# Similarity matmuls in neighbouring ticks, stage steps at the end of TensorE's tick

**Profile.** One profiled execution on the slowest core, in us unless ns is written; L12 is line 12 of the kernel. 1 busy time (PEld: TensorE's weight loads), 2 busy tenths in 40 slices (PEclk: granted clock), 3 DMA queues, 4 the chain that ended last, 5 costly groups with the idle time before them and its releaser, 6 DMA issues.

```text
span 2101.3 us, 27899 instructions
## 1 busy us (share of the span) xinstructions
PE 1659.5 (79%) x6978; PEld 584.6 (28%) x6978; DVE 1664.3 (79%) x8835; ACT 867.7 (41%) x1595; POOL 565.3 (27%) x1015
## 2 busy tenths in 40 slices
PE   2769998899998888888888887888877866866342
PEld 2422233233332223322233232322222222222111
DVE  3134735566679999989898999899889789899996
ACT  0001652455554545444454445454544352442211
POOL 4010010110212332323241423233232232234443
PEclk9995998799999999999999999999999796975555
DMA  1021120211211101202030202120200020000000
GB/s 41 20 56 30 27 41 26 46 33 54 47 26 51 43 15 22 55 27 41 1 77 16 51 1 46 36 51 21 46 6 26 1 46 6 26 1 10 1 11 10
DMA packets 35514, 62.64 MB, mean 30 GB/s; under 512 B 9652, under 2 KB 10520, under 8 KB 35352
## 3 DMA queue, kind: packets, MB, share of 16 engines
q1 hardware_dynamic: 35352, 60.87, 12.2%
HBM read 39.35 MB, written 20.97 MB: 29 GB/s over the span
## 4 chain that ended last, share of the span: by engine, by line
DVE 45%; PE 40%; issue 5%; ACT 4%; DMA 3%; SPq 2%; POOL 0%; POOLq 0%; ACTq 0%; DVEq 0%
DVE mx L862 13%; DVE simr L809 7%; PE PS L1099 7%; PE PS L1034 6%; PE PS L1052 6%; PE PS L1062 5%; DVE srt L814 5%; DVE srt L803 4%; DVE candr L841 3%; DVE candr L829 3%; DMA part_scratch<-parts 2%; PE PS L991 2%; DVE top L823 2%; DVE top L834 2%; PE PS L1109 1%
## 5 line engine op out<-in xcount | busy, mean ns | idle before, releaser
L862 DVE TENSOR_REDUCE mx<-PS 128x1 f32<-128x512 f32 x1024 | 665.4, 680 | 226.3 <-PE PS L1034 223.7
L653 ACT ACTIVATE P<-PS 128x512 f32<-128x512 f32 x1024 | 567.7, 593 | 384.7 <-PE PS L1052 380.6
L1034 PE MATMUL PS<-Ks,Qs 128*128 128x512 bf16 x1024 | 419.7, 413 | 113.6 <-DVE mx L862 81.8
L1052 PE MATMUL PS<-Qs,Ks 128*128 128x512 bf16 x1024 | 410.0, 407 | 30.3 <-ACT P L653 27.3
L1062 PE MATMUL PS<-P,vt 128*32 128x512 f32 x2048 | 294.3, 649 | 0.0
L991 PE MATMUL PS<-sim_w,TC 128*128 128x512 f32 x256 | 180.3, 794 | 94.9 <-ACT sim L617 94.1
L1052 PEld LDWEIGHTS PS<-Qs,Ks 128*128 128x128 bf16 x1024 | 104.2, 104 | 416.7 <-ACT P L653 260.9
L809 DVE MATCH_REPLACE8 simr<-srt,sim 128x64 f32<-128x64 f32 x1024 | 200.3, 208 | 0.0
L1034 PEld LDWEIGHTS PS<-Ks,Qs 128*128 128x128 bf16 x1024 | 102.2, 101 | 319.2 <-DVE mx L862 229.5
L1099 PE MATMUL PS<-Y,conv_t 65*64 65x512 f32 x576 | 151.9, 679 | 2.1 <-POOL Y L567 2.1
L814 DVE MAX8 srt<-simr 128x8 f32<-128x64 f32 x1024 | 139.2, 209 | 0.0
(11 more groups left out here) (159 smaller groups left out, 1902.1 us busy)
## 6 DMA issues: line engine op xcount, KB each, us to landing
part_scratch<-parts SPq DMA_DIRECT2D x48, 256.0 KB, 3.7
Qs<-part_scratch SPq DMA_DIRECT2D x96, 128.0 KB
Ks<-part_scratch SPq DMA_DIRECT2D x96, 128.0 KB
X<-in_x SPq DMA_DIRECT2D x8, 512.0 KB, 3.6
t_scratch<-T SPq DMA_DIRECT2D x8, 512.0 KB, 2.6
T_res<-t_scratch SPq DMA_DIRECT2D x8, 512.0 KB, 4.0
X_res<-in_x SPq DMA_DIRECT2D x8, 512.0 KB, 4.9
out_dram<-late SPq DMA_DIRECT2D x16, 256.0 KB, 2.0
```

What stands on the lines that cost most here:

```text
L653: act.activation(P[:, d % 2, n % HEADS, :], PS[:, ST[n % 2], :], ACT.Exp, scale=float(HD) ** -0.5).then_inc(p_ready, 1)
L862: dve.tensor_reduce(mx[:, half, it, h, kh:kh + 1], PS[:, MX[n % 2], :], AX.X, ALU.max).then_inc(mx_done, 1)
L1034: pe.matmul(PS[:, MX[n % 2], :], Qs[o % 2][:, h, q0:q0 + 128], Ks[o % 2][:, h, kh * HALF:(kh + 1) * HALF], start=True, stop=True).then_inc ...
L1052: pe.matmul(PS[:, ST[n % 2], :], Ks[s][:, h, 128 * c:128 * c + 128], half_of(Qs[s][:, h, :], half), start=True, stop=True).then_inc(st_rea ...
```

**Timings so far.**

| what | value |
|---|---|
| time, median of 3 runs (lowest to highest) | 2099.58 us (2091.43 to 2106.76) |
| time of the profiled execution | 2103.1 us |
| its span in the profile | 2101.3 us |
| PE busy | 1659.5 us, 79% |
| DVE busy | 1664.3 us, 79% |
| ACT busy | 867.7 us, 41% |
| POOL busy | 565.3 us, 27% |
| mean granted TensorE clock | 0.876 |
| row maxima (L862) on DVE | 1024 of 680 ns, 665.4 us |
| convolution matmuls (L1099) on PE | 576, 151.9 us |
| similarity matmuls (L991) on PE | 256, 180.3 us |

**Task.**

```python
# conv block
t = cbs(x, cv1_w, cv1_bn, 0)                       # 1x1 conv, batch norm, silu
ys = [t[:, :64], t[:, 64:]]
for i in range(2):
    yi = ys[-1]
    z = cbs(yi, m_cv1_w[i], m_cv1_bn[i], 1)        # 3x3 conv
    qkv = conv2d(z, m_qkv_w[i])                    # 4 heads of 16, 1024 positions
    logits = einsum('bhdi,bhdj->bhij', q, k + r) * 16 ** -0.5
    out = einsum('bhij,bhdj->bhdi', softmax(logits), v)
    ys.append(yi + silu(bn(conv2d(out, m_cv2_w[i]))))
x = x + cbs(concatenate(ys), cv2_w, cv2_bn, 0)
# retrieval layer, for each of 8192 tokens
sim = einsum('pbnhd,hkpd->pbnhk', x @ W_q, keys)   # 2 sides, 8 heads, 64 keys
sx, sy = top_k(sim[0], 16), top_k(sim[1], 16)
scores, pk_idx = top_k(sx[..., :, None] + sy[..., None, :], 16)
h = gelu(einsum('bnd,bnhkd->bnhk', x, down[pk_idx]))
t = t + einsum('bnhk,bnhkd->bnd', softmax(scores) * h, up[pk_idx])
```

**Change tried.** TensorE issued both similarity halves of a unit at pieces 0 and 1, often in one tick; now the tables SIMS_AT and HIDDEN_AT put them into two neighbouring ticks and the expert matmul (L1003) two ticks after the last unit's piece 0. ScalarE copies a half out in the next tick, behind two exponentials, where it did so at the end of pieces 1 and 2. A stage step's matmuls move on TensorE from behind the second score to behind the fourth, ahead of the weighing; ScalarE's part follows one tick later, and VectorE's part of the tick before moves from the start of the tick to its second turn. VectorE's product of the expert matmul moves from piece 3 to piece 4. The computation is the same.

```diff
--- before.py
+++ after.py
@@ -330,11 +330,20 @@
                 LAST_AT[tick] = (f, p)
                 if p in (2, 4):
                     OUT_AT[tick] = (f, p // 2 - 1)
-        FIRST_AT = {SORT_AT[0] - 2: 0, SORT_AT[0] - 1: 1}
 
         def last_before(tick, *steps):
 
             return sum(t < tick and p in steps for t, (f, p) in LAST_AT.items())
+
+        SIMS_AT = {SORT_AT[0] - 3: (0, 0), SORT_AT[0] - 2: (0, 1)}
+        HIDDEN_AT = {}
+        for tick, pieces in sorted(PIECE_AT.items()):
+            for u, p in pieces:
+                if p == 0 and u + 1 < ALL:
+                    assert tick not in SIMS_AT and tick + 1 not in SIMS_AT
+                    SIMS_AT[tick], SIMS_AT[tick + 1] = (u + 1, 0), (u + 1, 1)
+                if p == 0 and u < ALL and u % TILES == TILES - 1:
+                    HIDDEN_AT[tick + 2] = u // TILES
 
         TICKS = range(min(STAGE), max(max(PIECE_AT), max(LAST_AT)) + 1)
         STACK_READS = 16 * 2 * len(Q_PART) + 16
@@ -630,8 +639,6 @@
                     for to, of in ((e_all, cand[:, v % 3, :, :]), (e_rest, candr2[:, v % 2, :, :])):
                         act.activation(to[:, v % 2, :, :], of, ACT.Exp,
                                        scale=rstd2[v // TILES % 2][:, v % TILES:v % TILES + 1]).then_inc(e_ready, 1)
-                if p in (1, 2) and u + 1 < ALL:
-                    evacuate_sim(u + 1, p - 1)
 
             def last_piece(f, p):
                 if p in (1, 3):
@@ -717,21 +724,21 @@
                 for q, step in project_at(tick):
                     if step == 0:
                         take_pv(q)
+                if tick - 1 in SIMS_AT:
+                    evacuate_sim(*SIMS_AT[tick - 1])
+                if tick - 1 in STAGE:
+                    stage(tick - 1, *STAGE[tick - 1])
+                for d in attend_at(tick):
+                    exponential(HEADS * d + 2)
+                for d in attend_at(tick):
+                    exponential(HEADS * d + 3)
                 if tick - 1 in STAGE:
                     stage_late(tick - 1, *STAGE[tick - 1])
-                for d in attend_at(tick):
-                    exponential(HEADS * d + 2)
-                if tick in STAGE:
-                    stage(tick, *STAGE[tick])
-                for d in attend_at(tick):
-                    exponential(HEADS * d + 3)
                 for q in rows_at(tick):
                     max_rows(q)
                 for q, step in project_at(tick):
                     if step == 2:
                         projected(q)
-                if tick in FIRST_AT:
-                    evacuate_sim(0, FIRST_AT[tick])
                 for u, p in PIECE_AT.get(tick, ()):
                     piece(u, p)
                 if tick in LAST_AT:
@@ -787,7 +794,7 @@
 
             def piece(u, p, part):
                 rows = range(FH * part, FH * part + FH)
-                if u % TILES == TILES - 1 and p == 3 and u < ALL and part == 0:
+                if u % TILES == TILES - 1 and p == 4 and u < ALL and part == 0:
                     f = u // TILES
                     dve.wait_ge(h_ready, f + 1)
                     dve.wait_ge(rstd2_ready, f + 1)
@@ -943,8 +950,6 @@
                                              in1=PS[:, CH, :], op0=ALU.add, op1=ALU.mult).then_inc(t_ready, 1)
 
             for tick in TICKS:
-                if tick - 1 in STAGE:
-                    stage(tick - 1, *STAGE[tick - 1])
                 for q in rows_at(tick):
                     negated_parts(q)
                 pieces, tiles = PIECE_AT.get(tick, []), scores_at(tick)
@@ -954,6 +959,8 @@
                         row_max(n)
                     for u, p, part in steps[turn * len(steps) // 4:(turn + 1) * len(steps) // 4]:
                         piece(u, p, part)
+                    if turn == 1 and tick - 1 in STAGE:
+                        stage(tick - 1, *STAGE[tick - 1])
                     if turn == 1:
                         for q, step in project_at(tick):
                             normalise(q, step)
@@ -986,23 +993,18 @@
                 f, t = u // TILES, u % TILES
                 if u + half > 0:
                     pe.wait_ge(sim_in, 2 * u + half)
+                need(pe, hs_ready, (u - 1) // TILES)
                 if t + half == 0:
                     pe.wait_ge(tc_ready, 2 * (f + 1))
                 pe.matmul(PS[:, FFN, :], TC[f % 2][:, 128 * t:128 * t + 128], sim_w[:, half * HALF:(half + 1) * HALF],
                           start=True, stop=True).then_inc(sim_ready, 1)
 
-            def piece(u, p):
-                if u % TILES == 0 and p == 0:
-                    need(pe, hs_ready, u // TILES)
-                if p < 2 and u + 1 < ALL:
-                    sims(u + 1, p)
-                if u < ALL and u % TILES == TILES - 1 and p == 2:
-                    f = u // TILES
-                    pe.wait_ge(sim_in, 2 * min(u + 2, ALL))
-                    for t in range(TILES):
-                        last = pe.matmul(PS[:, FFN, NC * t:NC * t + NC], TC[f % 2][:, 128 * t:128 * t + 128], down_t[:, :],
-                                         start=True, stop=True)
-                    last.then_inc(h_ready, 1)
+            def hidden(f):
+                pe.wait_ge(sim_in, 2 * min(TILES * (f + 1) + 1, ALL))
+                for t in range(TILES):
+                    last = pe.matmul(PS[:, FFN, NC * t:NC * t + NC], TC[f % 2][:, 128 * t:128 * t + 128], down_t[:, :],
+                                     start=True, stop=True)
+                last.then_inc(h_ready, 1)
 
             def general_free(tick):
                 need(pe, nrow_ready, rows_taken(tick))
@@ -1171,7 +1173,7 @@
 
             for tick in TICKS:
                 lead, rest = shifted_at(tick)
-                pieces, tiles = PIECE_AT.get(tick, []), scores_at(tick)
+                tiles = scores_at(tick)
                 for n in lead:
                     shifted(n)
                 for n in rest[:1]:
@@ -1192,18 +1192,18 @@
                     shifted(n)
                 for n in tiles[2:3]:
                     scores(n)
-                if tick in FIRST_AT:
-                    sims(0, FIRST_AT[tick])
-                for u, p in pieces[:1]:
-                    piece(u, p)
+                if tick in HIDDEN_AT:
+                    hidden(HIDDEN_AT[tick])
+                if tick in SIMS_AT:
+                    sims(*SIMS_AT[tick])
                 for n in rest[3:]:
                     shifted(n)
                 for n in tiles[3:]:
                     scores(n)
+                if tick in STAGE:
+                    stage(tick, *STAGE[tick])
                 for d in attend_at(tick):
                     weigh(d)
-                for u, p in pieces[1:]:
-                    piece(u, p)
                 if tick in LAST_AT:
                     last_piece(tick, *LAST_AT[tick])
```

**Predicted.** VectorE was taken to bound the kernel from 600 to 1,500 us, busy 829 of 900 us. Terms: 2,100 - 30 (VectorE's score waits) - 10 (rest of span) + 10 (convolution) = 2,070 us, range 2,035 to 2,105 us.

**Effect.** Slower: a run takes 1.6% more time than it did.

| | before | after |
|---|---|---|
| time, median (lowest to highest) of 4 runs | 2096.25 us (2091.43 to 2106.76) | 2130.88 us (2118.99 to 2134.42) |
| span of the profiled execution | 2101.3 us | 2128.6 us |
| PE busy | 1659.5 us | 1670.9 us |
| DVE busy | 1664.3 us | 1656.4 us |
| mean granted TensorE clock | 0.876 | 0.873 |

The ratio is 1.0161, with a 95% interval of 1.0126 to 1.0196: the change made the kernel slower by 1.6%.

The account below looks back on a forecast made before the run.

Parts of the forecast that it names:

- The step that failed: TensorE's stage matmuls at tick's end: waits for VectorE's half of a stage step, 10.2 and 9.9 us among others, should shrink.
- The similarity term: TensorE between two similarity matmuls of one tick: its 22.6 us wait for ScalarE to empty the bank should nearly go.
- The convolution term: Before the next tick's first score: convolution half plus weighing, 4.51 + 1.06 us, outlast VectorE's remaining work; 10 us lost.
- My strongest way to the other side: Convolution plus weighing starve maximum and exponential 1 us more at each of 32 halves, nothing returns: 2,130 us; slower, chance 0.12.

Follow-up runs that it names:

- the similarity part alone: Kernel before plus similarity halves in neighbouring ticks, later expert matmul and ScalarE copies behind the second exponential; stage steps stay where they were: 2098.04 us, ratio 1.0015.

**Why the prediction was wrong.**

I forecast 2,070 us, faster by over 1%; the kernel took 2130.88 us against 2096.25 us, slower by 1.6%.

**The main cause.** The change moved VectorE's half of each stage step from the start of its tick into its second turn, behind two row maxima and half a piece of the sort, and that is what made the kernel slower. With that one call put back to the tick's start, and all the rest of the change kept, the kernel took 2053.26 us (ratio to before 0.9799, 0.9754 to 0.9844): 78 us less than with the whole change. With the call behind one maximum it took 2079.15 us, behind two 2096.72 us, behind two and half a piece of the sort 2130.88 us.

**The step that failed.** "A stage step at the tick's end has VectorE's answer to the one before from the second turn, so those waits should shrink too." I took the matmul's move by half a tick as slack and the second turn as early enough, and did not count that VectorE's answer moved back by about as much. The stage matmuls' waits were 102.4 us over the span before and 98.6 us after; with VectorE's call at the tick's start they were 16.6 us. In one step of the kernel after, the matmul of a finished image's mean stood 2.39 us for a residual that VectorE added behind 0.59 us of a maximum and 1.02 us of sort; with the call at the start of the tick the same matmul did not wait. The weighing and the next tick's shifted scores queue behind such a wait: ScalarE's exponential stood 6.02 us there. I had let VectorE get back some 30 of the 59.9 us that it waited for scores from 600 to 1,700 us; it waited 90.7 us.

These waits are not the whole of the 78 us. Against the kernel with VectorE's call at the start, the stage matmuls waited 82.0 us more over the span, but TensorE waited 41.9 us less for the maximum (110.1 against 152.0 us). And with the call behind one maximum the kernel lost the first 26 us while the stage matmuls waited 19.3 us, hardly more than 16.6; what that first step costs by is open.

**The clock.** From 1,440 to 1,460 us the granted clock was 1.00; around the end of that wait of 2.39 us it was 0.51 from 1,460 to 1,467 us, and a score matmul took 0.63 us, not 0.39. The Trainium skill, in "TensorE: Matmul & The Clock Gate", section "What's actually happening", says that a monitor sets the clock of the array by how busy TensorE has been recently; this fall fits it, but behind a wait of the same matmul and the same length at 1,018.1 us the clock stayed at 1.00. Between the whole change and the kernel with VectorE's call put back, the same 6,978 matmuls were busy for 1670.9 and 1604.4 us, at a mean granted clock of 0.873 and 0.900, so 66.5 of the 87.0 us between the two spans are shorter matmuls, and 20.5 us less idle time (the latter's profiled execution was 10 us under its median). I had priced waits by their length alone. That the stage matmuls' waits are what lowered the clock is not shown: with VectorE's call behind one maximum, TensorE spent 74 us more at the lower clock (1.2 GHz; 481 against 407 us) with 2.7 us more of them. Whether VectorE would have stood as long without the lower clock, no run separates either.

**The similarity term.** I expected the 22.6 us of waits for the emptied bank, from 600 to 1,700 us, to go, and time to come back for them. They went (94.1 to 55.9 us over the span), but with the similarity part alone the kernel took 2098.04 us, ratio 1.0015 (0.9989 to 1.0042): the waits for the exponential and for the maximum took their place, 15.2 to 31.4 us and 50.4 to 62.7 us on TensorE's side. Beside the moved stage steps the same part was worth 43 us (2173.56 us without it, 2130.88 us with it). In the profiles, the similarity part alone gained 20 us behind the 865th of the 1,024 score matmuls (606.5 against 626.8 us), where the waits for the emptied bank are longest (55.1 against 85.6 us), and lost 26 us between the start of the sort and there (900.2 against 874.2 us). There the exponential's and the maximum's waits grew, and TensorE was at the lower clock for 140 us, not 85. So the term was worth something where TensorE waited for the bank most, and not in the stretch from which I took it.

**The convolution term.** I added 10 us to the time for convolution and weighing standing together ahead of the next score. The traces show no such loss, but they are too coarse to exclude it: the pairs of ticks with the two convolution halves, the 13 that lie wholly between scores, took 238.9 us before and 237.3 us after, and 220.1 us with the similarity part alone, where the convolutions stand as they did before. My strongest way to the other side, 2,130 us, came near the time by luck, through this mechanism. The end of TensorE's tick is not what made the kernel slower: with VectorE's call at the tick's start, TensorE's and ScalarE's stage parts in their new places made it 45 us faster (2053.26 us, against 2098.04 us with the similarity part alone). And with TensorE's stage matmuls put back behind the second score, and VectorE still in its second turn, the kernel took 2431.7 us.

**A loss that I did not name.** The queries, keys and values are ready later by the moves, and TensorE waits for the stacks from memory: 28.8 us before, 42.6 us after, 38.3 us with VectorE's call at the tick's start. Most of this term stays with the other moves, and the kernel is faster all the same.

**What to carry to other kernels.**

When engines walk through one list of ticks, a step that goes back and forth between two of them is a loop: moving one engine's half of it gains slack only if the other half does not move the same way. Put the half that answers as early in its engine's tick as it can stand and the half that asks as late, and check what work lies ahead of the answer, in us; here one maximum ahead of the answer cost 26 us over the kernel, two 43 us, and two with half a piece of the sort 78 us. The Trainium skill, in "Perfetto Trace Analysis", section "Optimization Strategy", says to find the gaps on the engine, name what it waits for, and make that start sooner; here the listed waits of the stage matmuls named VectorE in the kernel before already, and it was the start of the answer, not of the matmul, that had to be early.

**What I had not expected of the hardware.**

In the kernel after, the granted clock fell in the course of a wait of TensorE of 2.39 us that ended at 1,460.8 us, and was 0.51 from 1,460 to 1,467 us. It stayed at 1.00 for the 6.9 us behind a wait of the same matmul and length that ended at 1,018.1 us. In the 20 us up to the ends of these waits TensorE was busy 15.08 and 15.07 us. What set the two apart does not show in these rows.

In the profile of the kernel with the similarity part alone, the stretch from the first to the 321st score matmul took 408.3 us, against 422.2 us for the same instructions in the kernel before; up to the start of the sort it was 446.9 against 460.8 us, with 61 and 99 us at the lower clock. One profile of such a stretch is not exact to a few per cent, so the small differences between kernels rest on the timed runs.
